# First attention of an eight-core transformer kernel: q and k projected already transposed, k and v for four key heads at a time

**Profile.** The page is one execution under the profiler, slowest core; times in us unless marked ns, Lnnn a source line. Parts: engine busy times, 40 slices in busy tenths (PEclk is TensorE's granted clock), DMA queues, the critical chain, the costliest instruction groups (busy, mean ns, idle before and its releaser), DMA issues.

```text
span 343.9 us, 6948 instructions; the slowest of 8 cores (341.4 to 343.9 us)
## 1 busy us (share of the span) xinstructions
PE 329.1 (96%) x2253; PEld 270.8 (79%) x2253; DVE 236.9 (69%) x735; ACT 213.8 (62%) x556; POOL 166.5 (48%) x210
## 2 busy tenths in 40 slices
PE   8969999999999999999999999999999999999993
PEld 3749878797887978779687878887899867758992
DVE  3478889798897988989855015673357787743984
ACT  3267978879788897878965310483525788812430
POOL 0644255269576586655121150039855996411431
PEclk9998999999999999999999999999999999999998
DMA  7179310011010010100100000400263123000000
GB/s 221 69 174 314 129 48 19 14 50 30 2 31 3 0 32 1 32 1 2 33 1 0 3 0 2 153 0 11 112 194 90 48 70 108 2 0 2 2 2 30
DMA packets 6515, 17.51 MB, mean 51 GB/s; under 512 B 1488, under 2 KB 2128, under 8 KB 6096
## 3 DMA queue, kind: packets, MB, share of 16 engines
q1 hardware_dynamic: 6480, 17.07, 16.4%
HBM read 16.81 MB, written 0.26 MB: 50 GB/s over the span
## 4 chain that ended last, share of the span: by engine, by line
PE 83%; DVE 6%; POOL 5%; issue 3%; ACT 2%; POOLq 0%; DVEq 0%; ACTq 0%
PE bank L358 12%; PE bank L394 11%; PE bank L374 10%; PE bank L323 9%; PE bank L407 8%; PE bank L1581 5%; PE bank L1261 4%; PE bank L1274 3%; PE bank L993 3%; PE bank L346 3%; PE bank L135 2%; PE bank L383 2%; PE bank L1021 2%; PE bank L1296 2%; POOL w_a L1140 2%
## 5 line engine op out<-in xcount | busy, mean ns | idle before, releaser
L528 ACT ACTIVATE a_probs<-bank,a_nmax 128x256 f32<-128x256 f32 (+3 forms) x128 | 66.8, 529 | 12.9 <-DVE a_nmax L626 10.5
L626 DVE CUSTOM_DVE_ANT_0 bank<-bank,mask_rows 128x256 f32<-128x256 f32 (+3 forms) x128 | 60.9, 509 | 11.3 <-PE bank L358 11.1
L358 PE MATMUL bank<-a_k_t,a_q_t 128*128 128x256 f32 (+2 forms) x256 | 62.1, 351 | 2.2 <-ACT a_probs L528 1.2
L536 ACT COPY a_probs_t<-bank 128x512 f32<-128x512 f32 x64 | 36.6, 588 | 24.7 <-PE bank L374 24.3
L374 PE MATMUL bank<-ident,a_probs 128*128 128x128 f32 x320 | 50.0, 276 | 0.0
L745 POOL TENSOR_TENSOR a_qk<-a_q_cos,a_q_sin 128x320 f32<-128x320 f32 x32 | 27.9, 873 | 39.5 <-DVE a_q_sin L617 39.2
L358 PEld LDWEIGHTS bank<-a_k_t,a_q_t 128*128 128x128 f32 x256 | 39.2, 192 | 5.0 <-issue 2.7
L374 PEld LDWEIGHTS bank<-ident,a_probs 128*128 128x128 f32 x320 | 39.2, 142 | 4.9 <-ACT a_probs L528 1.3
L323 PE MATMUL bank<-a_w_qkv,x_t 128*128 128x384 f32 x192 | 39.8, 346 | 0.9 <-issue 0.9
L394 PE MATMUL bank<-a_probs_t,a_v 128*64 128x512 f32 (+3 forms) x256 | 38.0, 439 | 0.7 <-ACT a_spread L540 0.7
L323 PEld LDWEIGHTS bank<-a_w_qkv,x_t 128*128 128x128 f32 x192 | 32.7, 190 | 2.2 <-issue 1.1
(11 more groups left out here) (174 smaller groups left out, 660.9 us busy)
## 6 DMA issues: line engine op xcount, KB each, us to landing
a_w_raw<-in_w_qkv SPq DMA_DIRECT2D x8, 384.0 KB, 4.5
w_raw<-in_w_experts SPq DMA_DIRECT2D x5, 512.0 KB, 3.5
a_ug_raw<-in_w_ug SPq DMA_DIRECT2D x8, 256.0 KB, 2.9
a_w_out<-in_w_o SPq DMA_DIRECT2D x1, 2048.0 KB, 14.2
raw_room<-in_w_experts SPq DMA_DIRECT2D x4, 512.0 KB, 4.3
down<-in_w_dp SPq DMA_DIRECT2D x1, 1024.0 KB, 7.5
raw_room<-in_w_qk SPq DMA_DIRECT2D x1, 1024.0 KB, 5.8
a_o_t<-in_x_cols SPq DMA_DIRECT2D x1, 512.0 KB, 3.9
```

Of the source, the lines that this page charges most:

```text
L358: mm = pe.matmul(s_bank[c][:, col:col + wide], q_t[:, h, t * P:(t + 1) * P], k_t[m][:, 0:wide], start=(m == 0 and (t, col) == tiles[0]), s ...
L528: e = act.activation(probs[:, h % 2, PROB_AT[t]:PROB_AT[t] + w], s_bank[c][:, col:col + w], ACT.Exp, bias=nmax[:, h % 2, s:s + 1], scale=- ...
L536: act.copy(probs_t[:, h, 512 * c:512 * (c + 1)], t_bank[c][:]).then_inc(taken[c], 1)
L626: m = dve.tensor_tensor_reduce(at, at, mask_rows[:, T - (t + 1) * P:], -1.0, -MASKED, ALU.add, ALU.min, nmax[:, h % 2, s:s + 1])
```

**Starting point.**

| | before |
|---|---|
| time, median of 3 | 346.54 us |
| profiled execution, span of its slowest core | 343.9 us |
| TensorE busy (matmul) | 329.1 us, 96% |
| VectorE / ScalarE / GpSimd busy | 236.9 / 213.8 / 166.5 us |
| 32 to 176 us, the attention loop: TensorE | 144.0 of 144 us |
| the same stretch: VectorE, ScalarE, GpSimd, summed from its six windows | 123.2, 120.7, 80.1 us |
| 0 to 8 us: moved by DMA | 209 GB/s |
| issue to landing, own_rows 256 KB / a_ug_raw 256 KB / a_w_raw 384 KB | 2.0 / 2.9 / 4.5 us |

**Computes.**

```python
HQ, HK, DH = (32, 8, 64)
def _rotate_half(t):
    return jnp.concatenate([-t[..., DH // 2:], t[..., :DH // 2]], -1)
g = HQ // HK
scale = DH ** (-0.5)
q = (x @ Wq).reshape(B, T, HQ, DH).transpose(0, 2, 1, 3)
kv = (x @ Wkv).reshape(B, T, 2, HK, DH)
k = kv[:, :, 0].transpose(0, 2, 1, 3)
v = kv[:, :, 1].transpose(0, 2, 1, 3)
k = jnp.repeat(k, g, axis=1)
v = jnp.repeat(v, g, axis=1)
cos, sin = _rope_tables(T, x.dtype)
q = q * cos + _rotate_half(q) * sin
k = k * cos + _rotate_half(k) * sin
scores = jnp.einsum('bhqd,bhkd->bhqk', q, k) * scale
scores = jnp.where(causal, -jnp.inf, scores)
attn = jax.nn.softmax(scores.astype(jnp.float32), axis=-1).astype(x.dtype)
out = jnp.einsum('bhqk,bhkd->bhqd', attn, v)
out = out.transpose(0, 2, 1, 3).reshape(B, T, HQ * DH)
return out @ Wo
```

**Modification.** q is projected with the weights as the stationary operand and x as the 512-column moving one, in two halves of 32 dimensions of all four heads, so that it comes out transposed. k is projected in the same way for four key heads at once, and v for four key heads at once by rows: phase 0 ahead of the loop, phase 1 of k in group 2 and of v in group 3. The rotary tables are widened and transposed once. VectorE multiplies each half by cos and sin, GpSimd adds (at the start VectorE, for q), and DMAs of 32 rows bring the halves of one head together, twice over, in q_rows and k_rows. From there q is rounded by GpSimd (for the first group by ScalarE) and k by ScalarE; VectorE writes the rests. The waits of the norm rows use semaphores common to all sublayers, with an offset each. The helpers that sum, round and place serve this change alone; the removed bodies are those printed above.

```diff
-            RAW, RING = 3, 2
-            w_raw = tmp("w_raw", [P, RAW, KC, COLS])
-            w_qkv = [tmp(f"w_qkv{n}", [P, RING, KC, COLS], F32R) for n in range(2)]
+            RAW, RING = 2, 2
+            HD = DH // 2
+            PER = P // HD
+            w_raw = tmp("w_raw", [P, RAW, KC * HEADS, DH])
+            w_q = [tmp(f"w_q{n}", [P, RING, 2, KC * P], F32R) for n in range(2)]
             w_out = tmp("w_out", [P, HQ * DH // P, D])
-            rope = tmp("rope", [P, 2, TT, DH])
-            q_cos = tmp("q_cos", [P, 2, QK_COLS])
-            q_sin = tmp("q_sin", [P, 2, QK_COLS])
-            qk = tmp("qk", [P, TT, HEADS + 2, DH])
-            v_next = tmp("v_next", [P, TT, DH])
-            v = tmp("v", [P, TT, DH])
+            cos_t, sin_t = tmp("cos_t", [P, T]), tmp("sin_t", [P, T])
+            q_rot = tmp("q_rot", [P, 4, T])
+            q_rows = tmp("q_rows", [P, HEADS, T])
+            v_late = tmp("v_late", [P, TT, PER * DH])
...
+            KV_RAW_AT, KV_AT, K_ROT_AT, V_FIRST_AT = 6, 8, 12, 14
+            K_PART_AT = (2, KV_RAW_AT)
+            K_ROWS_AT = (4, 1, 3, 5, 7, 9, 11, 15)
+            with ExitStack() as room:
+                sb("a0_before_kv", [P, KV_AT, T], F32, room)
+                w_k, w_v = zip(*[(sb(f"a0_w_k{n}", [P, 2, KC * P], F32R, room), sb(f"a0_w_v{n}", [P, KC, PER * DH], F32R, room))
+                                 for n in range(2)])
...
+            rope = probs[:, 1, 0:2 * TT * DH].rearrange("p (n t d) -> p n t d", n=2, t=TT)
+            rope_rows = probs[:, 0, 0:2 * TT * P].rearrange("p (n t c) -> p n t c", n=2, t=TT)
...
+                def place_q(g, h):
+                    sp.wait_ge(q_summed, 2 * (g + 1))
+                    if g:
+                        sp.wait_ge(q_t_ready, (g - 1) * HEADS + h + 1)
+                    for n in range(4):
+                        sp.dma_start(q_rows[n * HD:(n + 1) * HD, h, :],
+                                     q_rot[h * HD:(h + 1) * HD, n % 2, :]).then_inc(q_in[h], 16)
+                def place_k(g):
+                    j, ph = g % PER, g // PER
+                    if g == 1:
+                        sp.wait_ge(x_t_ready, 1)
+                    sp.wait_ge(k_summed, 2 * (ph + 1))
+                    if ph:
+                        sp.wait_ge(v_done, 4)
+                        if K_ROWS_AT[g] >= V_FIRST_AT:
+                            sp.wait_ge(pv_done, 2 * PER)
+                    for n in range(4):
+                        sp.dma_start(k_rows(g)[n * HD:(n + 1) * HD], k_rot(ph, n % 2)[j * HD:(j + 1) * HD]).then_inc(
+                            k_rest_in if j else k_first_in, 16)
...
                 sp.dma_start(x_raw, x_cols).then_inc(x_in, 16)
+                sp.dma_start(rope, c_rope).then_inc(rope_in, 16)
+                load_kv(0)
...
+                load_kv(1)
+                place_k(0)
+                for h in range(HEADS):
+                    place_q(0, h)
+                for g in range(1, PER):
+                    place_k(g)
...
+                for i in range(LAST):
+                    for h in range(HEADS):
+                        place_q(i + 1, h)
+                    if i == V_AT:
+                        place_k(PER)
+                    if i == V_AT + 1:
+                        for g in range(PER + 1, G0):
+                            place_k(g)
+                    if i + RAW + 1 < G0:
+                        load_group(i + RAW + 1)
+                    if i:
+                        load_ug(i + 1)
...
-                def project_terms(i, t, terms):
...
+                q_terms = [(s, m, kc) for s, m in BY_WEIGHT for kc in range(KC)]
+                x_terms = [(s, m, kc) for s, m in TERMS for kc in range(KC)]
+                def q_products(g, s, terms):
+                    for m, n, kc in terms:
+                        mm = pe.matmul(q_bank(g, s)[:], w_q[m][:, g % RING, s, kc * P:(kc + 1) * P], x_t[n][:, kc, :],
+                                       start=(m, n, kc) == q_terms[0], stop=(m, n, kc) == q_terms[-1])
                     return mm
-                def turn_qk(i, n):
...
+                def k_products(ph, s, terms):
+                    for m, n, kc in terms:
+                        mm = pe.matmul(k_bank(ph, s)[:], w_k[m][:, s, kc * P:(kc + 1) * P], x_t[n][:, kc, :],
+                                       start=(m, n, kc) == q_terms[0], stop=(m, n, kc) == q_terms[-1])
+                    return mm
...
+                def project_v(ph, n):
+                    pe.wait_ge(wv_split, ph + 1)
+                    if ph:
+                        pe.wait_ge(q_taken, 3 * (V_AT + 2))
+                        pe.wait_ge(v_ready, 2 * ph + n)
+                    for t in (2 * n, 2 * n + 1):
+                        for s, m, kc in x_terms:
+                            mm = pe.matmul(v_bank(ph, n)[:, (t % 2) * PER * DH:(t % 2 + 1) * PER * DH], x_t[s][:, kc, t * P:(t + 1) * P],
+                                           w_v[m][:, kc, :], start=(s, m, kc) == x_terms[0], stop=(s, m, kc) == x_terms[-1])
+                    mm.then_inc(v_done, 1)
...
+                keep_clock(pe, misc, 14)
+                pe.wait_ge(rope_wide, 2)
+                pe.wait_ge(consts_in, 16 * CONSTS)
+                for n in range(2):
+                    for t in range(TT):
+                        mm = pe.transpose(t_bank[n][:, t * P:(t + 1) * P], rope_rows[:, n, t, :], ident[:])
+                    mm.then_inc(rope_turned, 1)
                 pe.wait_ge(x_rounded, 1)
-                keep_clock(pe, s_bank[0], 8)
+                pe.wait_ge(wk_rounded, 1)
+                for s in range(2):
+                    k_products(0, s, q_terms[:KC])
                 pe.wait_ge(w_rounded, 1)
-                for t in range(TT + 1):
...
-                keep_clock(pe, s_bank[0], 5)
+                for s in range(2):
+                    q_products(0, s, q_terms[:KC])
+                pe.wait_ge(x_t_ready, 1)
+                pe.wait_ge(wk_split, 1)
+                for s in range(2):
+                    k_products(0, s, q_terms[KC:]).then_inc(k_done, 1)
+                pe.wait_ge(w_split, 1)
+                for s in range(2):
+                    q_products(0, s, q_terms[KC:]).then_inc(q_done, 1)
+                pe.wait_ge(tables_ready, 2)
+                for n in range(2):
+                    project_v(0, n)
+                keep_clock(pe, s_bank[2], 8)
                 for c in (2, 0, 1):
                     score(0, 0, c)
                 for i in range(G0):
                     def beside(t):
-                        if i < LAST:
-                            project(i + 1, t)
-                        else:
+                        if i == LAST:
                             put_out(0, AT_SLOT[t], AT_SLOT[t + 1])
+                        elif t == 0:
+                            project_q(i + 1, 1)
+                        elif t >= 2 and i == K_AT:
+                            project_k(1, t - 2)
+                        elif t >= 2 and i == V_AT:
+                            project_v(1, t - 2)
+                    if i < LAST:
+                        project_q(i + 1, 0)
...
-                    if i < LAST:
-                        for n in range(3):
-                            turn_qk(i + 1, n)
...
-                def round_qk(i, n):
...
+                def round_q(g, h):
+                    act.wait_ge(q_in[h], MOVES * (g + 1))
+                    act.copy(q_t[:, h, :], q_rows[:, h, :]).then_inc(q_rounded, 1)
+                def round_k(g):
+                    j, ph = g % PER, g // PER
+                    act.wait_ge(*((k_rest_in, MOVES * (PER - 1) * (ph + 1)) if j else (k_first_in, MOVES * (ph + 1))))
+                    if g:
+                        for c in range(CHUNKS):
+                            act.wait_ge(scored[c], g * HEADS)
+                    act.activation(k_t[0][:], k_rows(g), ACT.Copy, scale=SCALE0).then_inc(k_rounded, 1)
...
                 act.copy(x_t[0][:], x_raw).then_inc(x_rounded, 1)
+                round_keys_weights(0)
                 round_weights(0)
+                round_values_weights(0)
+                for n, table in enumerate((cos_t, sin_t)):
+                    act.wait_ge(rope_turned, n + 1)
+                    act.copy(table[:], t_bank[n][:]).then_inc(tables_ready, 1)
+                for n in range(2):
+                    act.wait_ge(v_done, n + 1)
+                    act.copy(v_first[:, 2 * n:2 * n + 2, :], v_bank(0, n)[:].rearrange("p (t c) -> p t c", t=2)).then_inc(v_ready, 1)
+                round_k(0)
+                for h in range(HEADS):
+                    round_q(0, h)
+                round_weights(1)
...
+                    if i == 1:
+                        round_keys_weights(1)
+                        round_values_weights(1)
...
-                def take_qk(i, t):
...
+                def take_q(g, s):
+                    dve.wait_ge(q_done, 2 * g + s + 1)
+                    if g and s == 0:
```

(131 more changed lines are left out.)

243 lines of the change are left out of this document (108 added, 135 removed).

**Forecast.** TensorE was taken to bound the loop. Terms: -13.4 (TensorE) + 6.5 (start) + 4 (group 1) + about 6 (stalls in seven groups) = about +3 us, so 349.5 us, range 341 to 358; slower 0.64.

**After the run.** The changed kernel takes 428.13 us (median of 4 runs, 420.43 to 433.44) against 346.59 us. The profiled execution took 420.43 us; its slowest core spans 418.6 us, against 343.9 us before. The forecast was 349.5 us and at most 358. The last two kernels are also compared core by core. The others are read on the slowest core of their profile.

What follows compares the result with a forecast made beforehand.

Steps and rivals of the forecast that it cites:

- Removed matmuls: TensorE in the loop: 5.5 us per group removed, 2.8 us added, second phases 2.8 us each; 13.4 us saved.
- Head 0 of q: Each group: q's first head rounded by GpSimd near 12.6 us, stalling VectorE about 1 us; about 6 us in all.
- The start: Ahead of the loop: a longer serial chain moves the first exponential from 20.88 to near 28 us, 6 to 7 us.
- Group 1: GpSimd in group 1: two extra 1024-element subtractions, about 2.5 us each, ahead of the first rounding; 4 us of stall.
- The strongest other way: In the loop: DMAs land in time, stalls hide in VectorE's slack, period 18.2 us, kernel 342 us; faster had chance 0.3.

Runs made afterwards that it cites:

- The last two kernels: Changed kernel with bulk loads behind the next weights too: 420.93 us; that kernel with VectorE's first rest of q later: 411.73 us.
- the two runs compared: The changed kernel's two runs without cores at a lower granted clock, 420.43 and 424.79 us; ratio 1.219 to the kernel before.

**Why the prediction was wrong.**

The forecast was 349.5 us; the kernel takes 428.13 us, or 422.61 us in the two runs compared. The main cause is the regrouping of q by small DMAs: with only those left out, and all other work in place, the kernel took 366.4 us. The forecast followed one head's DMAs only. It did not have what sixteen of them do to the queue: they delay the later heads, they delay the DMAs of k behind them, and the first sixteen of the loop stand behind bulk loads. The "mark" of a group below is its second spreading of the reciprocals, four transposes; before the change that of group 6, the last with a projection beside it, falls at 168.35 us, after it at 243.10 us.

- **Removed matmuls.** The forecast took 2.8 us for the 12 new matmuls of a group and 2.7 us saved per group. The matmuls took exactly that (six in 1.40 us at full clock). TensorE's busy time per group, with q's DMAs left out, was 19.2 us instead of 21.1 us, a saving of 1.9 us. The step that failed is that this would show as time: even then a group took 21.3 us, no less than before, with 2.2 us of idle TensorE. The longest of those waits, 1.1 us, stands behind VectorE's rest of q and the scaling of the attention product, which came late. The forecast had given the period 18 us without stalls.

- **Head 0 of q.** The forecast had it rounded about 12.6 us into a group; in group 5 it began 13.2 us after the first projection (193.84 to 207.03 us). That time was right, though its issues were sized too low. The failed step is "a stall of about 1 us in most groups": it followed one head only. Each DMA took 0.61 us to issue instead of the assumed 0.46 us, sixteen held the queue for 10 us, and the twelve of k in group 4 came after them, for 7.3 us more and 2.0 us to land. Groups 1 to 6 took 23.4 to 36.2 us instead of 19 to 20 us. With one DMA per head and the same bytes, group 4 fell from 36.2 to 26.9 us and the whole kernel from 422.6 to 392.4 us: four DMAs in place of one cost 30 us. The Trainium skill, "DMA: Bandwidth & Descriptors", section "Rules for kernel authors", advises one 128-partition transfer over transfers to disjoint halves of the partitions; these runs agree, with 392.4 us for one DMA of 128 partitions against 422.6 us for four of 32. The same page, section "Anatomy of one DMA — SWDGE (gpsimd) path", gives about 2.0 us as the fixed part of a DMA on GpSimd's path; these were issued by SyncE and 64 KB landed in 2.0 us.

- **Loads in front of them.** This term was missing altogether. The new program issues 3.8 MB for later work (the output weights and the next sublayer's) at 44.6 to 46.7 us, just ahead of the first regrouping in the loop, which landed at 65.4 us: a wait of 14.6 us in which one engine after the other ran dry. With the loads one place later the stall moved to the next load in the queue and the kernel took 418.4 us; with them behind that one too, group 0's mark came 10.1 to 16.0 us earlier on the six cores with a clock above 0.91, and that of group 6 4.0 to 16.4 us earlier. Before the change the same four loads were issued at 18.7 to 24.8 us, and nothing short of time was fetched behind them; in the new program they have to wait for the regrouping at the start. To issue them earlier, where the queue stood idle from 13.7 to 21.8 us, or from another engine, was not tried.

- **The start.** The forecast had the first exponential at 28 us; it came at 36.6 us. The chain was as described, but its terms were mis-sized: the forecast's 6 to 7 us were to hold the DMAs too. Sixteen DMAs of q ran from 24.3 to 34.1 us, behind four of k. Without q's DMAs the exponential came at 29.9 us, without k's for its head too at 28.1 us. What is left thus makes the start 7.2 us longer than the 20.9 us before, all that the forecast had; of this 3.9 us lie ahead of the first product, which waits for constants from memory and for the turned tables (13.37 against 9.46 us). The DMAs added 8.5 us more.

- **Group 1.** The forecast had 4 us of stall from two subtractions of 1024 elements on GpSimd. They have 512 elements and took 1.3 us each, and in the changed kernel they ran while the DMAs of q were under way: head 0 was rounded 4.15 us after its first issue (86.67 to 90.82 us), against 3.85 us in group 5, which has no such subtractions. So they held it up by some 0.3 us. The group took 23.4 us, within the 23 to 24 us that 19 to 20 and 4 us make, but that is luck. With q not regrouped the mechanism was there: GpSimd rounded q behind them, and the group took 23.8 us.

- **The clock.** It was not in the forecast. In the long stalls of groups 0, 3, 4 and 5 the granted clock falls to 0.50, the lower of its two levels, 1.2 GHz: from the first exponential to the mark of group 0 its mean was 0.65, and six matmuls that take 1.40 us at full clock took 2.94 us. TensorE's busy time rose from 329.1 to 340.4 us although its work shrank, and was 326.3 us in the kernel without q's DMAs. The lower clock comes after an engine wait and lengthens what follows it; how much of the loss that is was not measured apart. The Trainium skill, "TensorE: Matmul & The Clock Gate", section "What's actually happening", has a monitor set the clock by how busy the array has been recently; the rows agree: the mean is 0.65 in group 0 with its long stall, 0.83 in groups 4 and 5, and 1.00 in groups 1 and 2.

- **The strongest other way**, that DMAs land in time and the period falls to 18.2 us, was far off: not even without any DMA of q or k did it go below 21.3 us.

Summed at the mark of group 6, 74.8 us: 27.4 for four DMAs in place of one, 26.6 for the rest of q's DMAs (15.5 of it in group 0, where they stand behind the bulk loads), 3.4 for k's, 17.4 for what is left without them (start 7.2, groups 1 to 3 10.0, the others 0.2). These are differences between the slowest cores of the profiles, in the order in which the DMAs were taken out, and each holds its share of the clock; by the medians of the eight cores they are 28.7, 24.8, 2.4 and 17.1 us. How the 10.0 us split between the second phases of k and v and GpSimd's extra work was not tried apart.

**What to carry to other kernels.**

Price a layout change by DMA as a queue: count the issues, times what one takes on the issuing engine (0.6 us here), add the landing (2.0 us here), and follow the last transfer and what stands behind it, not only the first. Then read what is in front of it in the same queue, for here a short transfer that the loop waited for landed only after the large loads ahead of it (12.2 us in the median instead of 2.0). And where TensorE was saturated, work taken from it is worth only as much as the next engine's fixed order lets through (here nothing: 1.9 us less work in a group, which still took 21.3 us).

**What the runs showed of the hardware.**

Moving the 3.8 MB by one place moved a stall of the same size to another transfer: first GpSimd waited 14.6 us for q, then a load of 256 KB landed 15.3 us after its issue, against 3.4 us elsewhere. That q landed 1 us behind the last of these loads (65.4 and 64.4 us) fits a queue that is served in order; a second queue was not tried.

VectorE's rest of a q head took 689 ns when one input came from PSUM before the change. With both inputs in SBUF it takes 690 ns in the median but 1.82, 2.13 and 2.57 us where GpSimd works on two SBUF inputs beside it (at 118.2, 125.5 and 156.8 us), and 1.14 us at 98.8 us beside a rounding, which has one. The two timelines of the changed kernel around 125 us, VectorE:

```profile
125.48 2.13 DVE L750 TENSOR_TENSOR a_q_t<-a_q_rows,a_q_t 64x512 fp32r<-64x512 f32 x1
```

and GpSimd, whose two multiplications take 5.19 us instead of the 4.8 us before the change:

```profile
124.66 5.19 POOL L928 TENSOR_TENSOR down<-down,ws_down 128x1024 f32<-128x1024 f32 x2
```

The Trainium skill, "GPSIMD Engine Reference", section "Specifications", lists contention for the SBUF interfaces with VectorE instructions that have two SBUF inputs. The trace agrees: the mean of line 750 is 948 ns, against 689 ns for the same rest before the change.
